# Routing logits gathered in one PSUM bank by a shifted weight matrix, slot constants made a stage earlier

## The chip, the core and the metric

The kernel runs on one core of one Trainium2 chip. A core has five engines with queues of their own: PE (TensorE, matmuls; its weight loads are listed apart as PEld), DVE (VectorE), ACT (ScalarE), POOL (GpSimd) and SP (SyncE, which here only starts transfers). They meet at semaphores. Matmul results go to PSUM, eight banks of 128 rows x 512 floats; all else lies in SBUF. The metric is the device time of one execution in microseconds, as the median of several runs.

## The reference

16 batches; a sequence has T = 272 positions (144 from the image, 128 of text) of 128 channels, in float32. Cut to what matters here:

```python
h = concat(tokenise(x), txt)                       # [16, 272, 128]
h = h + state_space_block(layernorm(h))            # ends in y*silu(z) @ out_w, residual, layernorm
x = layernorm(h).reshape(N, 128)                   # N = 16*272 = 4352
logits = x @ Wr                                    # [N, 8 experts]
probs = softmax(logits, axis=0)                    # over all N positions, for each expert
vals, idx = top_k(probs.T, 1024)                   # 1024 positions for each expert
out_e = gelu(x[idx] @ W1 + b1) @ W2 + b2
h = h + zeros.at[idx].add(vals * out_e)
```

## The kernel before

The kernel has four stages. The first three end with a `fence`: each of PE, ACT, DVE and POOL drains, raises `stage_done[k]`, and waits until all four have done so. They are the start stage (tokens, first layernorm, input projection), the scan stage, and the **block stage**; the fourth part is the routing of positions to experts and then the expert network, which runs without a fence between them.

**Block stage** (`block_pe`, `block_act`, `block_dve`, `block_pool`). Channels lie on the 128 rows, positions along them; a batch is one step. Each engine walks through turns; in turn i it does its steps for batch i minus a lag that is written beside each step. For a batch: PE projects z (`z`, L1281, four matmul passes in all, since float32 takes two passes a matmul); ACT takes exp, log, exp of it (`z_e` L1308, `z_l` L1314, `z_s` L1318); DVE multiplies (`gate`, L1330), after which PE may overwrite the z bank of that parity two batches later; POOL multiplies by y (`gate_y`, L1357); PE projects (`outproj`, L1289); DVE adds the residual (L1342); a layernorm `norm1` runs over PE, DVE and ACT; DVE applies its affine part (L1337); POOL adds it to the saved h (`add`, L1352); a second layernorm `norm2` leaves the router's input in `xn`; and `logits` (L1296) multiplies it by the router's weights `wr_s`, 128 x 8. The result is 8 rows (the experts) x 272 in bank 7; ACT copies it to `lg`, which lies in the buffer `dt` (L1322), and PE may then write the bank again.

`pipelined` writes the first turns out, the middle ones as a loop of two turns with registers for the batch number, and the last ones out again. The loop begins at turn (largest lag of that engine) + 2, rounded up to even: turn 10 on PE, ACT and DVE, 8 on POOL. There are 23 turns on PE.

At the stage's start SP reads h back from DRAM into `work` (L1790, `h_back`). POOL waits for it ahead of all its turns (L1358), though only `add` reads it, and that step comes first in turn 6.

**Routing.** The search wants 128 rows (expert, batch) x 272, so SP moves each expert's row of `lg` to 16 rows of `lgr` by eight transfers (`route_sync`, L1413), each raising `lg_moved`. SP then starts the load of `w1` (4 MB with `w2`, into `dt`), waits for `lg_moved`, starts `w2`, and enters a loop that stores rows of x and h to DRAM (`group_store`, L1452). Meanwhile POOL copies groups of 512 positions (`group_cp`, L1429), PE transposes them (`group_mm`, L1437), ACT evicts them (`group_ev`, L1446). DVE makes the constants that the slot numbers need (L1555 to L1564, each waiting for the one before), waits for `lg_moved`, and takes the maximum of each row (L1566). PE, which has first the transposes of group 0 in its queue, turns that column into a row (L1484). After a softmax of four short steps the threshold of every expert is searched in 15 steps (L1586 to L1597), in each of which DVE counts and PE sums (L1495); PE does a group's transposes between two steps. ACT writes the probabilities to DRAM by three transfers (L1533), loads the table for gelu (L1535) and goes on with evictions. The expert network follows the search.

The lines on which the hand-over rests:

```python
L1411  def route_sync(sp):
L1412      for e in range(E):
L1413          sp.dma_start(lgr[e * B:(e + 1) * B, :], lg[e:e + 1, :, :]).then_inc(lg_moved, 16)
...
L1358  pool.wait_ge(h_back, 16)
L1359  pipelined(pool, (add, 6), (gate_y, 2))
```

## Time and profile before

| | |
|---|---|
| median of three runs | 740.6 us (735.58, 740.6, 743.42) |
| the profiled execution, its own time | 740.42 us |
| its span, first to last instruction | 738.4 us |
| busy: PE, DVE, ACT, POOL | 509.9, 448.5, 345.2, 314.6 us |
| block stage | about 355.1 to 458.5 us of the span |
| routing, to the end of the search's last step | about 458.5 to 513.5 us |
| expert network's last part, POOL busy | 151.20 us of the last 200 |

The span is the time that the trace covers; the execution's own time is 2.0 us longer. No engine is busy throughout: the time is a sum of stretches, each with a chain of its own, and a stretch is read in the timeline at its own place. In a timeline a row is one instruction, or several of one line in a row (x4), with the time of the first and the length of all; what stands in brackets is how long the engine was idle before and who ended that. PEld rows are the weight loads. SPq and ACTq rows are the queue's own work, such as starting a transfer.

### The profile page before, as it was taken

How to read it: one execution, taken by the hardware profiler on the slowest of the kernel's cores; microseconds unless marked ns; L12 is line 12 of the kernel's file. 1: busy time of each engine (PE TensorE's matmuls, PEld its weight loads, DVE VectorE, ACT ScalarE, POOL GpSimd, SP SyncE). 2: the span in 40 equal slices, each digit the busy share in tenths (PEclk: the TensorE clock that was granted, in tenths of full speed). 3: DMA queues.
4: the chain of work that ended last, by engine and by line, in shares of the span. 5: the costliest groups of instructions: out<-in, count | busy, mean ns of one | idle time of the engine just before them, and what ended most of it. 6: DMA issues, size and time to landing. Idle time of an engine off the chain costs nothing.

```text
span 738.4 us, 7954 instructions
## 1 busy us (share of the span) xinstructions
PE 509.9 (69%) x1998; PEld 323.8 (44%) x1999; DVE 448.5 (61%) x1032; ACT 345.2 (47%) x694; POOL 314.6 (43%) x261
## 2 busy tenths in 40 slices
PE   3999887661454365688688885355798879788781
PEld 2766554430222222233355542244475647465551
DVE  0379999977999989994255654556544343334110
ACT  1689999872343314452688874131123132323230
POOL 3000000001656546954233431121558878887875
PEclk9999999885555559999999998555899999999997
DMA  5313452426220306500300000833122323333323
GB/s 176 118 51 88 134 145 71 182 91 204 125 80 34 115 29 227 194 32 1 122 1 0 0 1 3 268 114 106 57 30 44 41 45 41 49 41 45 41 37 28
DMA packets 45953, 59.29 MB, mean 80 GB/s; under 512 B 10295, under 2 KB 38765, under 8 KB 45149
## 3 DMA queue, kind: packets, MB, share of 16 engines
q1 hardware_dynamic: 27808, 40.00, 16.4%
q0 software_dynamic: 12976, 17.99, 11.9%
q10 hardware_dynamic: 5132, 0.89, 0.7%
q8 instruction: 14, 0.23, 0.1%
q14 instruction: 23, 0.18, 0.1%
HBM read 38.25 MB, written 20.47 MB: 80 GB/s over the span
## 4 chain that ended last, share of the span: by engine, by line
PE 21%; POOL 20%; issue 18%; DVE 18%; ACT 12%; DMA 8%; SPq 1%; ACTq 1%; DVEq 0%; POOLq 0%
POOL out L1671 9%; POOL work L1661 4%; DVE work L1027 3%; PE psum L1710 2%; PE psum L229 2%; PE psum L1281 2%; DMA out<-work 2%; PE psum L1641 2%; DMA work<-x_rows,work 2%; DVE psum L1003 2%; DVE xs L1591 2%; PE psum L481 2%; ACT work L510 1%; ACT psum L875 1%; ACT work L246 1%
## 5 line engine op out<-in xcount | busy, mean ns | idle before, releaser
L1671 POOL DMA_INDIRECT out<-xs,work x64 | 100.8, 1574 | 27.8 <-issue 18.9
L1152 POOL TENSOR_TENSOR work<-dtx,work 128x544 f32<-128x544 f32 x16 | 20.3, 1270 | 173.2 <-DMA work<-bc_head 173.2
L1748 ACT ACTIVATE xs<-psum,vec 128x512 f32<-128x512 f32 x64 | 43.9, 687 | 102.8 <-PE psum L1700 101.2
L1648 DVE TENSOR_SCALAR_CACHE_REDUCE work<-psum,work 128x272 f32<-128x272 f32 x64 | 32.1, 501 | 86.9 <-PE psum L1641 86.8
L1661 POOL DMA_INDIRECT work<-x_rows,work x64 | 61.8, 966 | 30.4 <-issue 16.8
L1710 PEld LDWEIGHTS psum<-dt,xs 128*128 128x128 f32 x512 | 68.1, 209 | 3.2 <-issue 0.5
L1710 PE MATMUL psum<-dt,xs 128*128 128x128 f32 x512 | 68.2, 292 | 0.1
L808 PE MATMUL psum<-work,ident 128*128 128x272 f32 x64 | 34.9, 701 | 42.2 <-POOL work L1173 42.2
L881 ACT ACTIVATE psum<-first,vec 128x544 f32<-128x544 f32 (+1 forms) x28 | 24.9, 888 | 81.3 <-DVE first L1013 81.3
L1700 PE MATMUL psum<-work,dt 128*128 128x512 f32 x128 | 59.8, 593 | 0.8 <-DVE work L1651 0.8
L1641 PE MATMUL psum<-work 128*128 128x273 f32 x128 | 42.3, 426 | 10.6 <-DVE work L1631 9.3
L1013 DVE TENSOR_TENSOR_SCAN first<-work,psum 128x544 f32<-128x544 f32 (+1 forms) x28 | 48.0, 1715 | 1.0
L1027 DVE TENSOR_TENSOR_SCAN work<-psum,work 128x544 f32<-128x544 f32 (+1 forms) x28 | 47.4, 1694 | 0.1
L808 PEld LDWEIGHTS psum<-work,ident 128*128 128x128 f32 x64 | 18.8, 323 | 58.3 <-POOL work L1173 54.6
L560 DVE SCALAR_TENSOR_TENSOR xs<-work,convw_s,xs 128x272 f32<-128x272 f32 (+1 forms) x96 | 40.9, 494 | 3.0 <-ACT xs L519 3.0
L235 PE MATMUL psum<-work,meanm 128*128 128x272 f32 x96 | 32.9, 425 | 11.4 <-ACT work L241 10.4
L332 PE MATMUL psum<-xs,wdt 128*128 128x272 f32 (+1 forms) x128 | 35.6, 426 | 7.0 <-DVE work L407 6.5
L1763 DVE TENSOR_TENSOR xs<-psum,xn 128x512 f32<-128x512 f32 x16 | 11.1, 692 | 42.7 <-PE psum L1710 42.7
L1641 PEld LDWEIGHTS psum<-work 128*128 128x128 f32 x128 | 22.6, 203 | 30.2 <-issue 22.5
L1352 POOL TENSOR_TENSOR work<-work,dt 128x272 f32<-128x272 f32 (+1 forms) x16 | 12.2, 763 | 53.5 <-DVE dt L1337 53.5
L255 DVE TENSOR_TENSOR xn<-work,psum 128x272 f32<-128x272 f32 (+1 forms) x32 | 13.9, 434 | 31.3 <-PE psum L229 31.3
L332 PEld LDWEIGHTS psum<-xs,wdt 128*128 128x128 f32 x128 | 26.2, 208 | 14.7 <-issue 8.5
(231 smaller groups left out, 1185.9 us busy)
## 6 DMA issues: line engine op xcount, KB each, us to landing
first<-patches_in SPq DMA_DIRECT2D x16, 432.0 KB, 3.3
dt<-w_in SPq DMA_DIRECT2D x2, 2048.0 KB, 9.6
dt_tab<-dt SPq DMA_DIRECT2D x16, 255.0 KB, 3.3
dt_tab<-dtx SPq DMA_DIRECT2D x16, 255.0 KB, 3.8
work<-bc_tab SPq DMA_DIRECT2D x8, 510.0 KB, 6.7
h_save<-work SPq DMA_DIRECT2D x1, 2176.0 KB, 7.8
work<-bc_head SPq DMA_DIRECT2D x2, 1088.0 KB, 10.7
work<-h_save SPq DMA_DIRECT2D x1, 2176.0 KB, 8.6
```

What stands on the lines that cost most here:

```text
L235: pe.matmul(bank[6][:, 0:T], meanm[:, :], self.sqb[s], start=True, stop=True).then_inc(self.var, 1)
L332: mm = nc.tensor.matmul(bank[(4, 7)[h]][:, 0:T], wdt[:, k, h * P:(h + 1) * P], both(xs, b)[:, k, :], start=(k == 0), stop=(k == NH - 1))
L560: a = nc.vector.scalar_tensor_tensor(to, x_k, tap, to, ALU.mult, ALU.add)
L808: mm = nc.tensor.matmul(bank[6 + h][:, 0:B * HEAD], ident[:, :], x.log_half(s_w[x.w], h), start=False, stop=(x.k == NS - 1))
L1013: nc.vector.tensor_tensor_scan(x.flat(s_L[x.L]), x.flat(s_mask), x.flat(psU), 0.0, ALU.mult, ALU.add).then_inc(S["logsum"], 1)
L1027: nc.vector.tensor_tensor_scan(x.flat(s_w[x.w]), x.flat(psA), x.flat(s_w[x.w]), 0.0, ALU.mult, ALU.add).then_inc(S["state"], 1)
L1641: nc.tensor.matmul(slot_bank(i)[:, 0:T + 1], reach[u % 2][:, j * P:(j + 1) * P], diff, start=True, stop=True).then_inc(C["mm"], 1)
L1661: pool.indirect_dma_start(gath[u % 3][:, j, :], None, x_rows, bass.IndirectOffsetOnAxis(ap=idx[:, i:i + 1], axis=0)).then_inc(gathered[u % ...
L1671: pool.indirect_dma_start(out, bass.IndirectOffsetOnAxis(ap=idx[:, i:i + 1], axis=0), oute[u % 2][:, j, :], None, compute_op=ALU.add).then ...
L1700: nc.tensor.matmul(bank[f][:, 0:UNIT], w1_s[:, u // 2, f * P:(f + 1) * P], xe[u % 2], start=True, stop=True).then_inc(M["hid"], 1)
L1710: mm = nc.tensor.matmul(bank[5 + u % 2][:, j * P:(j + 1) * P], hid[u % 2][:, f, j * P:(j + 1) * P], w2_s[:, u // 2, f * P:(f + 1) * P], st ...
L1748: nc.scalar.activation(hid[u % 2][:, f, :], bank[f][:, 0:UNIT], ACT.Gelu, bias=vec[:, V_B1 + u // 2 * FT + f:V_B1 + u // 2 * FT + f + 1]). ...
```

## The change

- A widened router matrix `wr_w`, 128 x 144 floats, is zeroed, and the 8 columns of `wr_s` are put 16 apart. Batch b's matmul takes the 128 columns from 16 - b on as weights, so that expert e of batch b falls on row 16e + b and all other rows get zeros added; all 16 batches accumulate in bank 7. The evictions by ACT, `lg`, `route_sync` and `lg_moved` go. The maximum (DVE) and the exponential (ACT) read the bank itself. `w2` is loaded without a wait.
- PE writes out all turns of the block stage (`unrolled`): the weights' offset and the first and last flag differ with b.
- ACT's largest lag is now 6, so its loop begins at turn 8.
- The slot constants are made by DVE at the start of the block stage, before its first turn, in the buffer `first`, which the scan leaves free; the widened matrix is made there too.
- POOL's wait for `h_back` moves into `add` of batch 0.

```diff
+def unrolled(eng, *steps):
+    for i in range(B + max(g for _, g in steps)):
+        for body, g in steps:
+            if 0 <= i - g < B:
+                body(i - g, (i - g) % 2)
...
-        lg = view(dt[:, :, :, :].rearrange("p b h t -> p (b h t)"), B * T, B, T, rows=E)
+        wr_w = m.take(P + B)
+        logit = bank[7][:, 0:T]
...
             def logits(b, s):
                 pe.wait_ge(norm2.out, b + 1)
-                freed(pe, lg_ev, b, 1)
-                nc.tensor.matmul(bank[7][0:E, 0:T], wr_s[:, :], row(xn, b), start=True, stop=True).then_inc(lg_mm, 1)
-            pipelined(pe, (norm1.pe_mean, 5), (outproj, 4), (z, 0), (norm2.pe_mean, 6), (norm1.pe_var, 5),
+                if b == 0:
+                    pe.wait_ge(wr_wide, 2)
+                nc.tensor.matmul(logit, wr_w[:, B - b:B - b + P], row(xn, b), start=(b == 0),
+                                 stop=(b == B - 1))
+            unrolled(pe, (norm1.pe_mean, 5), (outproj, 4), (z, 0), (norm2.pe_mean, 6), (norm1.pe_var, 5),
                       (logits, 7), (norm2.pe_var, 6))
...
-            def logits(b, s):
-                act.wait_ge(lg_mm, b + 1)
-                nc.scalar.copy(row(lg, b), bank[7][0:E, 0:T]).then_inc(lg_ev, 1)
             pipelined(act, (norm1.act_square, 5), (z_s, 1), (z_e, 0), (norm2.act_square, 6), (norm1.act_rstd, 5),
-                      (z_l, 0), (logits, 7), (norm2.act_rstd, 6))
+                      (z_l, 0), (norm2.act_rstd, 6))
...
         def block_dve(dve):
+            made(1, nc.vector.tensor_copy(lane_no, lane[:, 0:1]))
...
+            made(8 + TPU, nc.vector.tensor_scalar(slot_no, slot_no, lane_no, None, ALU.add))
+            nc.vector.memset(wr_w, 0.0).then_inc(wr_wide, 1)
+            dve.wait_ge(wr_wide, 1)
+            nc.vector.tensor_copy(wr_w[:, B:B + P].rearrange("p (e b) -> p e b", b=B)[:, :, 0], wr_s[:, :]).then_inc(
+                wr_wide, 1)
...
             def add(b, s):
+                if isinstance(b, int) and b == 0:
+                    pool.wait_ge(h_back, 16)
                 pool.wait_ge(aff_ok, b + 1)
...
-            pool.wait_ge(h_back, 16)
             pipelined(pool, (add, 6), (gate_y, 2))
...
-            nc.scalar.activation(prob, lgr, ACT.Exp, bias=col(C_NEG), accum_out=col(C_SUM)).then_inc(rt_act, 1)
+            nc.scalar.activation(prob, logit, ACT.Exp, bias=col(C_NEG), accum_out=col(C_SUM)).then_inc(rt_act, 1)
...
-            made(1, nc.vector.tensor_copy(lane_no, lane[:, 0:1]))
...
-            dve.wait_ge(lg_moved, 16 * E)
-            did(nc.vector.tensor_reduce(col(C_MAX), lgr, AX.X, ALU.max))
+            did(nc.vector.tensor_reduce(col(C_MAX), logit, AX.X, ALU.max))
...
             sp.wait_ge(stage_done[2], 4)
-            route_sync(sp)
             sp.dma_start(w1_s, w1).then_inc(w_in, 16)
-            sp.wait_ge(lg_moved, 16 * E)
             sp.dma_start(w2_s, w2).then_inc(w_in, 16)
             rows_sync(sp)
```

How the change moves instructions stands in each engine's queue. In these lists `first`, `work`, `dt` and the like are the buffers; the names before the arrow are written, those behind it read. Line numbers of the changed kernel are 8 to 23 higher.

DVE at the start of the block stage, before (L1330 is `gate`, L1342 the residual, L255 a layernorm's subtraction):

```order
L755 UNCONDITIONAL_BRANCH
L1330 SCALAR_TENSOR_TENSOR dtx<-psum,vec,work 128x272 x6
L1342 SCALAR_TENSOR_TENSOR dt<-psum,vec,xn 128x272
L1330 SCALAR_TENSOR_TENSOR dtx<-psum,vec,work 128x272 x2
L255 TENSOR_TENSOR dt<-dt,psum 128x272
L1342 SCALAR_TENSOR_TENSOR dt<-psum,vec,xn 128x272
```

and now:

```order
L1338 CAST first<-lane 128x1
L1339 TENSOR_SCALAR first<-first 128x1
L1340 TENSOR_SCALAR first<-lowx,first 128x128
L1341 TENSOR_TENSOR first<-ident,first 128x128
L1342 MEMSET first 128x1
L1344 TENSOR_SCALAR first<-lowx 128x128 x4
L1345 TENSOR_SCALAR first<-lowx 128x16
L1346 TENSOR_SCALAR first<-lowx 128x64
L1347 TENSOR_SCALAR first<-first 128x64
L1349 MEMSET work 128x144
L1351 COPY work<-wr_s 128x8
L1357 SCALAR_TENSOR_TENSOR dtx<-psum,vec,work 128x272 x6
```

Eleven rows (fourteen instructions) stand ahead of the first gate (now L1357), the last two of which make the widened matrix.

PE, a turn's first half in the loop of the block stage, before (L229 a layernorm's mean, L1289 `outproj`, L1281 `z`; REGISTER_ALU and ISA rows work out addresses and counts):

```order
L94 REGISTER_ALU
L229 ISA
L229 MATMUL psum<-dt,meanm 128x272
L1286 REGISTER_ALU
L1289 ISA
L1289 MATMUL psum<-dtx,outw_s 128x272
L1289 ISA
L1289 MATMUL psum<-dtx,outw_s 128x272
L94 REGISTER_ALU
L1281 ISA
L1281 MATMUL psum<-xn,inw_s 128x272 x2
```

and the same turn now, written out to its end (L237 mean, L1298 `outproj`, L1290 `z`, L243 variance, L1306 `logits`):

```order
L237 MATMUL psum<-dt,meanm 128x272
L1298 MATMUL psum<-dtx,outw_s 128x272 x2
L1290 MATMUL psum<-xn,inw_s 128x272 x2
L237 MATMUL psum<-work,meanm 128x272
L243 MATMUL psum<-work,meanm 128x272
L1306 MATMUL psum<-xn,work 128x272
L243 MATMUL psum<-work,meanm 128x272
```

The register rows are gone from PE, and `logits` writes 128 rows.

SP from the end of the scan stage into the routing stage, before (L1790 reads h back, L1413 is `route_sync`):

```order
L771 DMA work<-bc_tab 128x1020 x4
L1790 DMA work<-h_save 128x4352
L1413 DMA xs<-dt 16x1x272 x8
L1793 DMA dt<-w_in 128x4096
L1795 DMA dt<-w_in 128x4096
L1461 UNCONDITIONAL_BRANCH
```

and now:

```order
L779 DMA work<-bc_tab 128x1020 x4
L1798 DMA work<-h_save 128x4352
L1800 DMA dt<-w_in 128x4096
L1801 DMA dt<-w_in 128x4096
L1484 UNCONDITIONAL_BRANCH
```

Nothing stands any more between the end of the block stage and the two weight loads (now L1800 and L1801).

## Rows read from the trace of the kernel before

**Rows 1.** Chain of waits, 350 to 384 us: start us, us, what.

```profile
355.14 8.62 DMA work<-h_save
...
363.92 1.34 POOL dtx L1357
```

**Rows 2.** Timeline, start of the block stage: start us, us, engine, line, operation.

```profile
358.83 0.91 DVE L1330 SCALAR_TENSOR_TENSOR dtx<-psum,vec,work 128x272 f32<-128x272 f32 x2 [17.26 <-ACT work L1318]
...
361.02 0.87 ACT L1308 ACTIVATE work<-psum,nvec 128x272 f32<-128x272 f32 x2 [0.17 <-PE psum L1281]
...
363.29 0.91 DVE L1330 SCALAR_TENSOR_TENSOR dtx<-psum,vec,work 128x272 f32<-128x272 f32 x2 [1.50 <-ACT work L1318]
...
364.74 0.66 ACT L1318 ACTIVATE work<-work 128x544 f32<-128x544 f32 x1
...
368.73 0.87 ACT L1308 ACTIVATE work<-psum,nvec 128x272 f32<-128x272 f32 x2 [3.34 <-PE psum L1281]
```

**Rows 3.** Windows: us; busy of PE, PEld, DVE, ACT, POOL; PEclk; DMA; GB/s.

```profile
365.00:366.00 1.00, 0.70 (x3) 0.62 (x4) 0.00 (x0) 0.39 (x1) 1.00 (x2) 0.98 0.00 0
...
367.00:368.00 1.00, 1.00 (x3) 0.69 (x3) 1.00 (x3) 0.00 (x0) 0.83 (x1) 0.50 0.00 0
```

**Rows 4.** Chain of waits, whole span: z projections of four turns.

```profile
380.16 1.18 PE psum L1281 x4
385.38 1.18 PE psum L1281 x4
...
401.64 1.18 PE psum L1281 x4
407.27 1.16 PE psum L1281 x4
```

**Rows 5.** Timeline: the gate of one written-out turn, and of one loop turn.

```profile
379.20 0.90 DVE L1330 SCALAR_TENSOR_TENSOR dtx<-psum,vec,work 128x272 f32<-128x272 f32 x2
...
400.58 0.90 DVE L1330 SCALAR_TENSOR_TENSOR dtx<-psum,vec,work 128x272 f32 x2
```

**Rows 6.** By source line, weight loads: duration ns min/median/max, first and last start.

```profile
L1296 PEld LDWEIGHTS psum<-xn,wr_s x32: 85/87/95, 382.7 to 457.0; 128*8 128x8 f32 x32
...
L235 PEld LDWEIGHTS psum<-work,meanm x12: 186/190/190, 439.3 to 450.1; 128*128 128x128 f32 x12
```

**Rows 7.** Timeline, end of the block stage and start of the routing stage.

```profile
458.08 0.38 ACT L1322 COPY dt<-psum 8x272 f32<-8x272 f32 x1 [1.64 <-PE psum L1296]
458.52 5.03 SPq L1413 DMA_DIRECT2D xs<-dt  x8
...
458.93 0.15 DVE L1555 CAST work<-lane 128x1 f32<-128x1 bf16 x1
...
459.46 0.60 POOL L1429 COPY work<-work 128x512 f32 x1
...
459.63 0.58 DVE L1558 TENSOR_TENSOR work<-ident,work 128x128 f32<-128x128 f32 x1
459.66 1.94 PE L1437 MATMUL psum<-ident,work 128*128 128x128 f32 x8 [1.61 <-POOL work L1429]
...
462.53 0.25 DVE L1564 TENSOR_SCALAR work<-work 128x64 f32<-128x64 f32 x1
...
465.31 0.43 DVE L1566 TENSOR_REDUCE xs<-xs 128x1 f32<-128x272 f32 x1 [2.53 <-DMA xs<-dt]
...
465.81 0.37 PE L1484 MATMUL psum<-ident,xs 128*1 128x128 f32 x1 [4.21 <-DVE xs L1566]
```

**Rows 8.** Timeline, routing stage to its fourth search step.

```profile
463.59 0.58 SPq L1793 DMA_DIRECT2D dt<-w_in  x1
...
471.49 7.84 ACTq L1533 DMA_DIRECT2D x_rows<-work  x2
...
479.36 1.28 ACT L1535 ACT_TABLE_LOAD   x1 [8.06 <-issue]
...
481.29 1.11 PE L1437 MATMUL psum<-ident,work 128*128 128x128 f32 x4 [3.56 <-ACT work L1446]
```

More of the change, by code:

```diff
@@ L1387, in build_program @@
         probs_t = m.take(KB, B, E)
[L1388 removed]
         reach = m.two(UNIT)
[L1390 removed]
         counted = m.take(T)
[L1392 to L1395 removed]
+        iota = view(first, 0, UNIT)
+        next_row, to_diff = (view(first, UNIT + i * P, P) for i in range(2))
+        slot_no, found = (view(first, UNIT + 2 * P + i * TILES, TILES) for i in range(2))
+        unit_no, unit_base = (view(first, UNIT + 2 * P + 2 * TILES + i * UNITS, UNITS) for i in range(2))
+        lane_no, lane_next = (view(first, UNIT + 2 * P + 2 * TILES + 2 * UNITS + i, 1) for i in range(2))
+        diff = view(first, UNIT + 2 * P + 2 * TILES + 2 * UNITS + 2, T + 1)
         idx = m.take(TILES, dtype=I32)
```

40 lines of the change are left out of this document (15 added, 25 removed).

## The prediction

> **What bounds the kernel now.** The chain of waits was read first, since no engine is busy throughout, and then the timeline at the two places where the chain goes through something that the change touches. The reader is to see two waits for transfers in it. At the start of the block stage the chain is a transfer, and then POOL [rows 1]: the read-back of h starts at 355.14, takes 8.62, and only then does POOL's first `gate_y` run, at 363.92. At the end of the block stage eight transfers of the logits are started one after the other for 5.03 us, the maximum waits for the last of them, and PE's transpose of that maximum begins at 465.81, 7.35 us after ACT's last eviction ended (458.08 + 0.38 = 458.46) [rows 7]. Between these lie some 20 turns that repeat every 5.2 to 5.6 us [rows 4], and behind them the search and the expert network, in which the change edits nothing.
>
> **The change part by part.** The sum is made against the profiled execution's own time, 740.42 us; the median of the runs is 0.2 higher, and the three runs spread over 8 us.
>
> *POOL's wait moved into `add`.* Why it costs time: PE's queue has `outproj` of batch 0 ahead of z of batch 4, `outproj` needs `gate_y`, and so ACT's z work stops. ACT had finished with batch 3 at 364.74 + 0.66 = 365.40 and began batch 4 at 368.73, after 3.34 us of idle time [rows 2]. Without the wait `gate_y` of batch 0 can follow the first gate (358.83 + 0.91 = 359.74), takes 1.34 [rows 1] and ends long before PE reaches `outproj`. What is late next is the gate two batches back: ACT's batch 2 began at 361.02, 1.28 after the end of gate 0, so batch 4 can begin 1.28 after the end of gate 2 (363.29 + 0.91 = 364.20), at 365.48, with ACT free at 365.40. That is 3.25 us earlier, and all later turns follow on it. The wait itself, now in front of `add` of batch 0, is over by then: the transfer has landed at 363.76, and `add` comes in turn 6.
>
> *The constants at the start of the block stage.* They took from 458.93 to 462.53 + 0.25 = 462.78, 3.85 us [rows 7]; the fill and the spread of the widened matrix are new, and I set them at 0.25 each by the nearest row (462.53). They begin when the stage opens, near 355.2, end near 359.6, and what is queued behind them on DVE is the first gate, at 358.83 before [rows 2]: 0.77 late at most, and 0 at least, since the gate's input was ready only just before 358.83. One of them took 0.58 while a POOL copy ran (459.46 + 0.60) [rows 7]; POOL has nothing to do at the start of the block stage. I take 0.45, so that the start of the stage gains 3.25 - 0.45 = 2.8 us. The Trainium skill, page "SBUF — State Buffer", section "Who interferes with whom", says that a DVE instruction with two SBUF inputs and a POOL instruction that reads SBUF block each other; the row agrees with that, and by it the delay would be 0.45, without it 0.77, a sum of -7.9 or -7.6.
>
> PE's clock fell from 0.98 to 0.50 of full speed, to 1.2 GHz, after PE's wait in that stretch [rows 3]. PE now waits less, in more pieces. If it falls all the same, z of batch 4, 1.18 us at full speed [rows 4], takes up to twice that, and the gain is 1.6 instead of 2.8.
>
> *Turns written out on PE.* A written-out turn lasts 385.38 - 380.16 = 5.22 us and a loop turn 407.27 - 401.64 = 5.63 [rows 4], 0.41 more. z follows the gate of its turn by 0.06 in the one (379.20 + 0.90 = 380.10 to 380.16) and by 0.16 in the other (400.58 + 0.90 = 401.48 to 401.64) [rows 4, 5]; that 0.10 is PE's own, and the rest lies between DVE and ACT, which keep their loops. Six turns lose 0.10: -0.6. ACT's loop begins two turns earlier, which costs at most 2 x 0.31; I take 0.2. Together -0.4, between -2.5 (all of 0.41 six times) and +0.6.
>
> *Wider logits.* A weight load of 8 columns took 87 ns, one of 128 columns 190 [rows 6]: 0.10 more, two for each batch, of which the second can lie under the first pass. In the turns PE waits for the gate anyway [rows 5], which hides it; in the last two batches there is no z left and PE is on the path: +0.2. Between 0 and 16 x 2 x 0.10 = 3.3. The 15 earlier evictions by ACT are removed without effect, since ACT idles in each turn; the last one, 0.38, stood on the path [rows 7]: -0.4.
>
> *The hand-over to the search.* 7.35 us lay between the end of the last eviction and the transpose of the maximum. DVE can now take the maximum at once, with the constants out of its way, but PE's queue has the transposes of group 0 in front, which end at 459.66 + 1.94 = 461.60 [rows 7], 3.14 after the eviction, and their POOL copies start with the stage as before. So 7.35 - 3.14 = 4.2 us go, not the whole: -4.2.
>
> *The weight loads and the fourth search step.* The loads start at once instead of at 463.59 [rows 8], 5.1 us earlier. Before, ACT was held while it started the probabilities' transfers, until 471.49 + 7.84 = 479.33, then loaded its table (479.36 + 1.28), and PE, with a search step queued behind the group's transposes, had waited 3.56 us for ACT's eviction when it went on at 481.29 [rows 8]. ACT's own start there moves by 4.2. If what holds it is the queue that the loads fill, its end moves by 5.1: 0 to -0.9, taken as -0.3.
>
> The sum: -2.8 - 0.4 + 0.2 - 0.4 - 4.2 - 0.3 = -7.9, which is 732.5 us. With all terms at their best (-3.25, -2.5, 0, -0.4, -4.2, -0.9) it is 729.2, at their worst (-1.6, +0.6, +3.3, -0.4, -4.2, 0) 738.1.
>
> **Rivals.** *The search resumes no earlier than before.* The fourth step hangs on ACT's transfers, not on DVE [rows 8]. If these end when they did, counted from the stage's end, the 4.2 and 0.3 are lost there: 737.0. For it speaks PE's long idle time in that row; against it that both ends of that wait, the loads and the softmax, begin earlier.
>
> *The weight loads are not hidden.* Each batch pays 0.21: 735.6 instead of 732.5. For it speaks that a load took twice as long with 128 columns; against it the idle time of PE in the turns. The Trainium skill, page "TensorE: Matmul & The Clock Gate", section "LDWEIGHTS (loading the stationary operand)", speaks against the change: a load's time goes with its columns, at 1.2 a nanosecond. By it 128 columns cost an estimated 100 ns more than 8; the rows agree, with 103.
>
> *No gain at the start.* Something else holds `outproj` or z there, such as DVE behind its constants for 3 us more than I count: 735.3.
>
> *Slower: the clock stays down in the block stage.* It fell in the startup [rows 3]. The place is the turns after it; a turn has 18 passes on PE, and a pass of z takes 1.18 / 4 = 0.295 [rows 4], so a turn at half clock costs up to 18 x 0.295 = 5.3 us more. From two such turns on the change loses (10.6 against 7.9): 743, and more with each. Against it: the clock came back before, with the same work queued.
>
> **How the numbers follow.** Forecast 0.72, search held 0.10, no gain at the start 0.08, loads not hidden 0.07, clock down 0.03. The predicted time is 732.5. About 1%, 7.4 us, is what a measurement of this kernel can tell from no change. The forecast's bounds reach to both sides of it: some 0.50 of the 0.72 lies beyond 7.4, and 0.22 within, to which the three middle cases add 0.25. So 0.50 faster, 0.47 the same, 0.03 slower. The range, 729 to 738, is set by the bounds and holds the three middle cases.
>
> **What would show it.** In the changed profile: ACT's fifth z exponential near 366 instead of 368.73, and no fall of the clock near 366; the first gate between 358.8 and 359.6; loop turns near 5.5; the logits' matmul 0.1 longer at the end alone; the transpose of the maximum about 3.1 us after the stage opens, straight behind the transposes of group 0; the fourth step's wait no longer than before; and the expert network as long as it was. It is wrong if the search's steps end as late as they did, if the turns lengthen, or if the expert network takes back what came before it.

## The result, and the profile of the changed kernel

The changed kernel takes 731.38 us (median of four runs, 726.87 to 739.06), the kernel before in the same comparison 740.85 (four runs, 735.58 to 743.42). The ratio is 0.9858, with a 95% interval of 0.9819 to 0.9896; it leaves out the run of 739.06, which counts as a slow one. The interval lies wholly below 1, so the gain, 1.0 to 1.8%, is clear of the spread of the runs, and just beyond the 1% that the prediction took for the least that can be told. The profiled execution of the changed kernel took 732.45 us with a span of 730.7, against 740.42 and 738.4.

For the comparison the span is cut at landmarks, each the start of one instruction: the read-back of h (SP), the z projections of batches 6 and 15 (PE), SP's first transfer behind the block stage, the search's first step and the threshold that ends its fourth (DVE), the first scan of the slot numbers (DVE), and the expert network's first gather (POOL). Lengths in us; "sum" runs from the read-back to the gather, "rest" from the gather to the end of the span.

| kernel | read-back at | to z 6 | to z 15 | to stage end | to step 1 | to 4th threshold | to scan | to gather | sum | rest | span |
|---|---|---|---|---|---|---|---|---|---|---|---|
| before | 355.14 | 19.80 | 49.10 | 34.48 | 11.59 | 12.55 | 32.17 | 8.29 | 167.98 | 215.28 | 738.4 |
| changed | 354.31 | 17.69 | 48.80 | 34.84 | 7.27 | 11.44 | 32.17 | 8.28 | 160.49 | 215.90 | 730.7 |
| forecast of the difference | | -2.8 | -0.4 | -0.2 | -4.2 | -0.3 | 0 | 0 | -7.9 | 0 | |
| difference | -0.83 | -2.11 | -0.30 | +0.36 | -4.32 | -1.11 | 0.00 | -0.01 | -7.49 | +0.62 | -7.7 |

**Start of the block stage.** Timeline of the changed kernel; the first row is a landmark, L1357 is `gate`, L1319 `z_e`, L1290 `z`, L1298 `outproj`.

```profile
354.31 0.32 SPq L1798 DMA_DIRECT2D work<-h_save  x1
...
355.01 0.29 DVE L1341 TENSOR_TENSOR first<-ident,first 128x128 f32<-128x128 f32 x1
...
356.72 0.20 DVE L1346 TENSOR_SCALAR first<-lowx 128x64 f32<-128x64 bf16 x1
...
357.51 0.17 DVE L1351 COPY work<-wr_s 128x8 f32<-128x8 f32 x1
...
357.92 0.91 DVE L1357 SCALAR_TENSOR_TENSOR dtx<-psum,vec,work 128x272 f32<-128x272 f32 x2 [0.23 <-ACT work L1329]
...
358.88 4.30 PE L1290 MATMUL psum<-xn,inw_s 128*128 128x272 f32 x8 [2.45 <-DVE dtx L1357]
...
362.98 2.02 PE L1298 MATMUL psum<-dtx,outw_s 128*128 128x272 f32 x4
...
366.19 0.86 ACT L1319 ACTIVATE work<-psum,nvec 128x272 f32<-128x272 f32 x2 [0.72 <-PE psum L1290]
```

The constants and the widened matrix end at 357.68, and the first gate begins at 357.92, after a wait of 0.23 for ACT, not for the constants. That is 3.61 after the read-back's start; before it was 358.83 - 355.14 = 3.69 [rows 1, 2]. So the constants delay nothing. PE no longer waits for the transfer: `outproj` runs at 362.98, and ACT's fifth exponential begins 11.88 after the read-back, where it was 13.59 [rows 1, 2]. But the eight passes of z at 358.88 took 4.30, 0.54 each, where four took 1.18 at full speed [rows 4]. The windows of the same stretch show why (columns as in [rows 3]):

```profile
355.00:360.00 5.00, 2.55 (x10) 1.73 (x9) 3.15 (x13) 4.86 (x9) 0.69 (x1) 0.85 0.97 359
360.00:363.00 3.00, 3.00 (x8) 1.81 (x7) 0.91 (x2) 1.85 (x5) 1.98 (x2) 0.50 0.35 148
363.00:366.00 3.00, 3.00 (x10) 2.30 (x9) 1.87 (x5) 2.41 (x5) 1.34 (x1) 0.61 0.00 0
366.00:369.00 3.00, 3.00 (x15) 2.47 (x14) 1.35 (x4) 2.78 (x7) 1.35 (x1) 1.00 0.00 0
...
445.00:455.00 10.00, 5.64 (x16) 2.87 (x14) 2.88 (x7) 3.50 (x8) 0.76 (x1) 0.78 0.01 2
```

PE's granted clock lies at 0.50, 1.2 GHz, from before 360 to after 363; it fell after PE's wait of 2.45, some six microseconds earlier in the stage than before [rows 3]. That does not show that the change brought the fall forward: in a second trace of the kernel before (x12, below) it fell as early as here.

**The turns.** PE's timeline, z of three successive turns in the part where DVE and ACT run their loops:

```profile
398.76 1.18 PE L1290 MATMUL psum<-xn,inw_s 128*128 128x272 f32 x4
404.29 1.18 PE L1290 MATMUL psum<-xn,inw_s 128*128 128x272 f32 x4 [0.17 <-DVE dtx L1357]
409.78 1.18 PE L1290 MATMUL psum<-xn,inw_s 128*128 128x272 f32 x4
```

A turn lasts 5.51 (half of 409.78 - 398.76), against 5.63 in [rows 4].

**End of the block stage and hand-over** (L1306 `logits`, L1574 the maximum, L1460 the transposes of group 0, L1507 the transpose of the maximum, L1594 the first step):

```profile
450.63 1.26 PE L1306 MATMUL psum<-xn,work 128*128 128x272 f32 x2 [0.88 <-DVE xn L269]
...
454.31 1.27 PE L1306 MATMUL psum<-xn,work 128*128 128x272 f32 x2 [1.51 <-DVE xn L269]
455.64 0.34 SPq L1800 DMA_DIRECT2D dt<-w_in  x1
...
456.05 0.44 DVE L1574 TENSOR_REDUCE xs<-psum 128x1 f32<-128x272 f32 x1
...
456.78 1.94 PE L1460 MATMUL psum<-ident,work 128*128 128x128 f32 x8 [1.19 <-POOL work L1452]
...
458.51 0.42 PE L1507 MATMUL psum<-ident,xs 128*1 128x128 f32 x1
...
462.91 0.16 DVE L1594 TENSOR_TENSOR xs<-xs,steps 128x3 int32<-128x3 int32 x1 [0.26 <-DVE xs L1585]
```

The maximum is ready at 456.49, and its transpose waits in PE's queue behind the eight transposes of group 0. It begins 2.87 after the stage's end; it was 465.81 - 458.52 = 7.29 [rows 7]. Of those 7.29 the transfers and the constants have gone, and the transposes are the new limit.

**The fourth search step** (L1556 ACT's start of the probabilities' transfers, L1558 its table load, L1602 the fourth threshold):

```profile
464.28 6.73 ACTq L1556 DMA_DIRECT2D x_rows<-work  x2
...
471.04 1.28 ACT L1558 ACT_TABLE_LOAD   x1 [6.96 <-issue]
...
472.98 1.12 PE L1460 MATMUL psum<-ident,work 128*128 128x128 f32 x4 [2.44 <-ACT work L1469]
...
474.35 0.16 DVE L1602 SCALAR_TENSOR_TENSOR xs<-psum,xs 128x3 f32<-128x3 f32 x1 [1.74 <-PE psum L1518]
```

ACT is held 6.73 instead of 7.84, and PE waits 2.44 for it instead of 3.56 [rows 8].

### The profile page after: what moved, and what is told of

Its sections match the earlier page's. It is cut to its first block and busy times, and to the rows that moved or that the text cites. A ratio compares the mean times of both kernels' runs of the same rounds, so it can differ in the third digit from the quotient of the medians.

```text
span 730.7 us, 7864 instructions
## 1 busy us (share of the span) xinstructions
PE 513.2 (70%) x1998; PEld 327.9 (45%) x1999; DVE 447.3 (61%) x1034; ACT 340.3 (47%) x678; POOL 314.9 (43%) x261
## 5 line engine op out<-in xcount | busy, mean ns | idle before, releaser
L1656 DVE TENSOR_SCALAR_CACHE_REDUCE work<-psum,first 128x272 f32<-128x272 f32 x64 | 32.0, 500 | 87.6 <-PE psum L1649 87.6
L1649 PE MATMUL psum<-first,work 128*128 128x273 f32 x128 | 43.1, 433 | 10.2 <-DVE work L1639 8.9
L243 PE MATMUL psum<-work,meanm 128*128 128x272 f32 x96 | 32.6, 422 | 11.4 <-ACT work L249 10.4
L1649 PEld LDWEIGHTS psum<-first,work 128*128 128x128 f32 x128 | 22.7, 204 | 30.1 <-issue 22.2
L340 PEld LDWEIGHTS psum<-xs,wdt 128*128 128x128 f32 x128 | 25.8, 204 | 15.2 <-issue 9.2
L1181 POOL TENSOR_TENSOR work<-work 128x544 f32<-128x544 f32 x16 | 19.9, 1243 | 28.3 <-ACT first L898 28.3
```

The source lines that it names most:

```text
L340: mm = nc.tensor.matmul(bank[(4, 7)[h]][:, 0:T], wdt[:, k, h * P:(h + 1) * P], both(xs, b)[:, k, :], start=(k == 0), stop=(k == NH - 1))
L1649: nc.tensor.matmul(slot_bank(i)[:, 0:T + 1], reach[u % 2][:, j * P:(j + 1) * P], diff, start=True, stop=True).then_inc(C["mm"], 1)
L1656: nc.vector.tensor_scalar(counted, at[:, 0:T], slot_no[:, i:i + 1], None, ALU.is_le, ALU.add, accum_out=found[:, i:i + 1]).then_inc(C["cou ...
```

## The experiments

The numbers of the stretches stand in this table, for all runs that follow. Beside each span stands the time of its execution.

| kernel | read-back at | to z 6 | to z 15 | to stage end | to step 1 | to 4th threshold | to scan | to gather | sum | rest | span (time) |
|---|---|---|---|---|---|---|---|---|---|---|---|
| x1_wait_alone | 357.86 | 17.14 | 49.11 | 34.85 | 11.59 | 12.36 | 32.18 | 8.29 | 165.52 | 215.62 | 739.0 (740.76) |
| x2_pe_unrolled | 350.10 | 21.42 | 48.56 | 35.59 | 11.58 | 12.62 | 32.16 | 8.31 | 170.24 | 215.76 | 736.1 (737.86) |
| x3_wide_alone | 352.12 | 19.71 | 49.11 | 35.28 | 11.59 | 12.63 | 32.17 | 8.30 | 168.79 | 216.39 | 737.3 (739.29) |
| x4_const_back | 358.38 | 17.72 | 48.81 | 34.85 | 9.08 | 11.62 | 32.17 | 8.29 | 162.54 | 215.28 | 736.2 (737.96) |
| x5_max_first | 356.33 | 17.73 | 48.81 | 34.86 | 6.64 | 11.99 | 32.14 | 8.29 | 160.46 | 216.01 | 732.8 (734.5) |
| x6_loads_in_pieces | 353.79 | 17.71 | 48.79 | 34.86 | 7.26 | 10.38 | 32.15 | 8.28 | 159.43 | 215.18 | 728.4 (730.1) |
| x7_all_written_out | 358.39 | 17.73 | 47.02 | 35.06 | 7.28 | 13.50 | 32.17 | 8.28 | 161.04 | 215.77 | 735.2 (736.94) |
| x8_dummies | 350.23 | 16.06 | 48.82 | 33.79 | 6.53 | 11.99 | 32.16 | 8.28 | 157.63 | 215.44 | 723.3 (725.03) |
| x9_together | 361.31 | 16.08 | 47.00 | 33.60 | 6.54 | 10.38 | 32.19 | 8.28 | 154.07 | 215.92 | 731.3 (733.05) |
| x10_softmax_first | 354.60 | 16.08 | 47.00 | 33.62 | 5.03 | 10.38 | 32.18 | 8.28 | 152.57 | 215.13 | 722.3 (724.09) |
| x11_after_again | 356.28 | 17.73 | 48.81 | 34.87 | 7.27 | 11.21 | 32.17 | 8.29 | 160.35 | 216.17 | 732.8 (734.57) |
| x12_before_again | 358.64 | 20.30 | 49.10 | 34.74 | 11.58 | 12.38 | 32.17 | 8.30 | 168.57 | 215.69 | 742.9 (744.88) |

The first column moves between 350.1 and 361.3 for kernels that are alike up to there, while a stretch behind it, between the two traces of one kernel, moves by 0.5 at most. A single time of one run therefore says little here; a theory is judged by its stretch. In x6, x9 and x10 SP's first transfer behind the block stage is a row store that waits for the transposes; there the stage's end is taken as DVE's first instruction behind the stage less 0.09, the distance of the two in the changed kernel.

**One part of the change at a time, on the kernel before.** *x1_wait_alone*: POOL's wait in `add` of batch 0, nothing else.

```diff
             def add(b, s):
+                if isinstance(b, int) and b == 0:
+                    pool.wait_ge(h_back, 16)
                 pool.wait_ge(aff_ok, b + 1)
...
-            pool.wait_ge(h_back, 16)
             pipelined(pool, (add, 6), (gate_y, 2))
```

> The kernel before with one edit: POOL's wait for the read-back of h stands in front of the add of batch 0 instead of in front of all turns. Theory: that wait alone is the gain at the start, and the constants that the changed kernel puts there cost nothing, so the stretch from the opening of the block stage (SP's read-back) to the z projection of batch 6, 19.80 us before and 17.69 in the changed kernel, is 17.4 to 17.9 here; all later stretches as before. Rival: the constants cost the changed kernel about 0.5 us, so this stretch is 17.2 or less here. Second rival: something else than the wait gave the gain, and it stays at 19.8.

Measured: 17.14 to z of batch 6, 2.66 less than before, and the stretches behind it within 0.4 of those before. So the wait alone gives the gain at the start. The number is the one that the first rival had: it is 0.55 better than in the changed kernel, which has the constants besides. The rival's cause is not borne out, since x4, below, does without the constants and has 17.72. What tells the two apart is the clock: here it lies low for a shorter time, and is back by 366, 8.1 after this run's read-back, as its windows show (the changed kernel has 0.50 and 0.61 between 5.7 and 11.7 after its own):

```profile
363.00:366.00 3.00, 3.00 (x8) 1.86 (x8) 0.91 (x2) 1.80 (x4) 2.60 (x2) 0.57 0.54 229
366.00:369.00 3.00, 2.19 (x11) 1.49 (x10) 1.32 (x3) 2.91 (x6) 0.94 (x2) 1.00 0.00 0
```

*x2_pe_unrolled*: PE's turns written out, nothing else.

```diff
-            pipelined(pe, (norm1.pe_mean, 5), (outproj, 4), (z, 0), (norm2.pe_mean, 6), (norm1.pe_var, 5),
+            unrolled(pe, (norm1.pe_mean, 5), (outproj, 4), (z, 0), (norm2.pe_mean, 6), (norm1.pe_var, 5),
                       (logits, 7), (norm2.pe_var, 6))
```

> The kernel before with one edit: PE's turns of the block stage are written out, DVE, ACT and POOL keep their loops. Theory: only PE's own 0.10 us a turn goes, so the stretch from z of batch 6 to z of batch 15 is 49.10 - 0.6 = 48.5 us. Rival: PE's register work is behind all of the 0.41 us by which a loop turn is longer, and the stretch is 46.6 us.

Measured: 48.56 for the nine turns, 0.54 less than before, near PE's own 0.10 for each of six turns. The changed kernel has 48.80; the 0.24 between them lies in the two turns behind z of batch 8, which last 5.39 and 5.44 there and 5.23 and 5.36 here. They are the two that ACT already loops there and still writes out here, so I put the 0.24 down to ACT's earlier loop; no run has that alone. The 21.42 ahead of it is the clock again, not the turns, of which none is a loop turn there: it fell early and stayed at 0.50 while PE ran without a pause, as this window of the run shows:

```profile
361.00:364.00 3.00, 3.00 (x7) 2.17 (x7) 1.10 (x3) 0.28 (x1) 2.21 (x2) 0.50 0.00 0
```

*x3_wide_alone*: the widened matrix, with one position for all batches; the 8 rows of the experts are evicted and moved as before.

```diff
...
-                nc.tensor.matmul(bank[7][0:E, 0:T], wr_s[:, :], row(xn, b), start=True, stop=True).then_inc(lg_mm, 1)
+                if isinstance(b, int) and b == 0:
+                    pe.wait_ge(wr_wide, 2)
+                nc.tensor.matmul(bank[7][:, 0:T], wr_w, row(xn, b), start=True, stop=True).then_inc(lg_mm, 1)
...
```

(DVE fills the matrix at the start of the block stage, by two instructions.)

> The kernel before with one edit: the logits' weights are padded with zeros to 128 columns and the product fills 128 rows of the bank, of which the first 8 are evicted as before. Theory: the longer weight loads lie under PE's wait for the gate, so z of batch 6 to z of batch 15 stays at 49.1 us within 0.1, and only the stretch from z of batch 15 to the end of the stage (34.48 us) grows, by 0.1 to 0.7. Rival: each batch pays 0.2 us, so that the first stretch is 50.7 to 51.0 us.

Measured: 49.11 for the turns (49.10 before) and 35.28 for the end of the stage (34.48), 0.80 more and so a little beyond the theory's 0.7. Against the two other traces with the old logits and the same loops on PE, x1 (34.85) and x12 (34.74), it is 0.43 and 0.54 more. The weight loads of this run, grouped by line and shape, and three of its matmuls in PE's timeline, all of the last batches:

```profile
L1299 PEld LDWEIGHTS psum<-xn,work 128*128 128x128 f32 x32 | 5.2, 203 | 16.8 <-DVE xn L261 10.4 <-issue 6.4
```

```profile
441.92 0.73 PE L1299 MATMUL psum<-xn,work 128*128 128x272 f32 x2 [0.42 <-DVE xn L261]
...
450.78 1.28 PE L1299 MATMUL psum<-xn,work 128*128 128x272 f32 x2 [0.88 <-DVE xn L261]
...
454.47 1.27 PE L1299 MATMUL psum<-xn,work 128*128 128x272 f32 x2 [1.51 <-DVE xn L261]
```

A load takes 203 ns on average, over twice the 87 of [rows 6], and costs nothing in the turns, where PE waits for `xn` in front of it (0.60 at 401.24). At the end most of the loss is the clock: 1.28 for what takes 0.73 at full speed. The kernel before also ends its block stage at a low clock (0.58 from 454 to 458.5), but there the fall comes behind the last logits matmul but one.

**One part undone.** *x4_const_back*: the changed kernel with the constants (not the widened matrix) made at the start of the routing stage again.

```diff
         def block_dve(dve):
...
-            made(1, nc.vector.tensor_copy(lane_no, lane[:, 0:1]))
...
-            made(8 + TPU, nc.vector.tensor_scalar(slot_no, slot_no, lane_no, None, ALU.add))
...
             did(nc.vector.memset(ones_t, 1.0))
...
+            made(1, nc.vector.tensor_copy(lane_no, lane[:, 0:1]))
...
+            made(8 + TPU, nc.vector.tensor_scalar(slot_no, slot_no, lane_no, None, ALU.add))
```

> The changed kernel with one edit undone: the slot constants are made in the routing stage again, ahead of the maximum; the widened matrix is still made at the start of the block stage. Theory: they stand in front of the maximum on DVE for 3.2 to 3.9 us, which is longer than the transposes of group 0 that hold PE, so that from the end of the block stage to the first search step it takes 9.0 to 9.6 us instead of 7.27. Rival: PE's transposes of group 0 cover them, and it stays at 7.3. The start of the block stage stays as it is in the changed kernel, 17.7 us, by the theory; if the constants delayed it there, it is 17.2 here.

Measured: 9.08 to step 1, 1.81 more than the changed kernel, and 17.72 to z of batch 6, the same. So moving the constants earns 1.8 of the 4.3 at the hand-over and costs nothing at the stage's start. Its timeline shows them between the stage's end and the maximum:

```profile
460.54 0.29 DVE L1565 TENSOR_SCALAR first<-lowx,first 128x128 f32<-128x128 bf16 x1
460.86 0.58 DVE L1566 TENSOR_TENSOR first<-ident,first 128x128 f32<-128x128 f32 x1
...
463.17 0.56 DVE L1571 TENSOR_SCALAR first<-lowx 128x64 f32<-128x64 bf16 x1
...
464.05 0.44 DVE L1574 TENSOR_REDUCE xs<-psum 128x1 f32<-128x272 f32 x1
...
464.55 0.37 PE L1493 MATMUL psum<-ident,xs 128*1 128x128 f32 x1 [1.72 <-DVE xs L1574]
```

The second and the third of these take 0.58 and 0.56 here, while POOL copies run, and took 0.29 and 0.20 in the changed kernel, where POOL was idle. The first takes 0.29 beside such a copy too, as it did without (354.69).

**What holds the search now.** *x5_max_first*: the transpose of the maximum ahead of PE's transposes of group 0.

```diff
-            for i in range(EARLY_G):
-                for a in "xh":
-                    group_mm(pe, a, i)
             pe.wait_ge(rt_dve, 2)
             nc.tensor.transpose(bank[4][0:1, 0:P], col(C_MAX), ident[:, :]).then_inc(rt_pe, 1)
+            group_mm(pe, "x", 0)
             mm(bank[5][:, 0:1], rowx[:, :], ident[0:1, 0:1], 4)
+            group_mm(pe, "h", 0)
```

> The changed kernel with one edit: in PE's queue the transpose of the maximum stands in front of the transposes of group 0, of which those of x follow it and those of h follow the next small matmul. Theory: the hand-over is now held by PE's queue alone, so from the end of the block stage to the first search step it takes 7.27 - 1.8 = 5.5 us (5.2 to 5.9); ACT, which evicts group 0 ahead of the exponential, is then near the path. Rival: ACT's evictions of group 0, which wait for the moved transposes, hold the exponential, and the stretch stays at 7.0 to 7.5 us.

Measured: step 1 comes at 6.64, between the two theories; it is 0.63 earlier, and the fourth threshold 0.55 later behind it; the sum, 160.46, is that of the changed kernel. Timeline rows of this run:

```profile
461.55 0.59 ACT L1469 COPY work<-psum 128x512 f32<-128x512 f32 x1 [0.91 <-PE psum L1460]
462.03 0.49 ACT L1542 ACTIVATE xs<-psum,xs 128x272 f32<-128x272 f32 x1
...
465.75 7.28 ACTq L1555 DMA_DIRECT2D x_rows<-work  x2
```

ACT's exponential stands behind its evictions of group 0, so that only part of the gain comes through, and ACT is then held 7.28 instead of 6.73: the end of the hold stands still, at 473.03, 15.3 after SP's first load in this run (457.72). In the changed kernel it is 471.01 - 455.64 = 15.4, and in the kernel before 479.33 - 463.59 = 15.7 [rows 8].

*x6_loads_in_pieces*: the two weight loads cut into eight pieces each, one of each in every turn of SP's loop of row stores.

```diff
             with sp.Fori(0, NG) as i:
                 group_store(sp, i)
+                for dst, src in ((w1_s, w1), (w2_s, w2)):
+                    sp.dma_start(dst[:, bass.ds(i, 1), :], src[:, bass.ds(i, 1), :]).then_inc(w_in, 16)
...
-            sp.dma_start(w1_s, w1).then_inc(w_in, 16)
-            sp.dma_start(w2_s, w2).then_inc(w_in, 16)
```

> The changed kernel with one edit: the two 2 MB loads of the expert weights are cut into eight pieces each, one pair of pieces behind each group's row stores in SP's loop. Theory: ACT's start of the probabilities' transfers was held by the queue that the loads fill, so that it takes under 2 us instead of 7.2, the fourth search step no longer waits, and from the first search step to the threshold of the fourth it takes 10.3 us instead of 11.44 (12.55 before). Rival: the starts of these transfers take their time by themselves, and the stretch stays at 11.4. Second rival: the pieces delay the row stores between them, and the search waits at later steps: the search takes longer than its 31.09 us from the fourth threshold on.

Measured: 10.38 to the fourth threshold, 1.06 less, the other stretches unchanged and the expert network not later (215.18 for the rest). Timeline:

```profile
459.58 1.00 SPq L1488 DMA_DIRECT2D dt<-w_in  x2
...
463.79 2.10 ACTq L1559 DMA_DIRECT2D x_rows<-work  x2
...
465.91 1.28 ACT L1561 ACT_TABLE_LOAD   x1 [2.32 <-issue]
...
467.17 1.09 PE L1460 MATMUL psum<-ident,work 128*128 128x128 f32 x4
```

ACT is held 2.10 instead of 6.73 (under 2 was expected), and PE's transposes no longer wait for it. Nothing of ACT's own transfers was changed: it was SP's loads that held them.

**Two costs of the block stage.** *x7_all_written_out*: the changed kernel with the turns of ACT, DVE and POOL written out as well.

```diff
-            pipelined(act, (norm1.act_square, 5), (z_s, 1), (z_e, 0), (norm2.act_square, 6), (norm1.act_rstd, 5),
+            unrolled(act, (norm1.act_square, 5), (z_s, 1), (z_e, 0), (norm2.act_square, 6), (norm1.act_rstd, 5),
                       (z_l, 0), (norm2.act_rstd, 6))
```

(and the same for DVE and POOL.)

> The changed kernel with one edit: DVE, ACT and POOL also write out all turns of the block stage. Theory: what is left of a loop turn's extra time lies on DVE and ACT, so that every turn takes the 5.22 us of a written-out one and the stretch from z of batch 6 to z of batch 15 falls from 48.80 to 9 x 5.22 = 47.0 us. Rival: PE's wider logits or the instructions' fetching hold the turns at 5.4 to 5.5, and it stays above 48.3.

Measured: 47.02 for the turns, 1.78 less than in the changed kernel; two turns of PE's timeline are 5.23 apart, and a written-out turn lasted 5.22 in [rows 4]. But the fourth threshold comes 2.06 later behind step 1 than in the changed kernel (13.50), more than the turns gain:

```profile
397.02 1.18 PE L1290 MATMUL psum<-xn,inw_s 128*128 128x272 f32 x4
402.25 1.19 PE L1290 MATMUL psum<-xn,inw_s 128*128 128x272 f32 x4
...
466.85 8.79 ACTq L1556 DMA_DIRECT2D x_rows<-work  x2
```

The hold ends 17.4 after SP's first load here (458.19), as in x4; in the nine other traces with whole loads it is 15.2 to 15.8. Why the loads hold ACT two microseconds longer in these two is open. So it is a longer hold that takes this run's gain. A hold of the usual length would not: the loads begin at the stage's end, so that what the block stage gains moves the hold's end too, as x8 shows next, which keeps its 2.7.

*x8_dummies*: the changed kernel with matmuls on PE whose result nobody reads, seven among the first z projections and nine in PE's turns 17 to 21 (of 0 to 22).

```diff
                 mm.then_inc(z_mm, 1)
+                for _ in range({1: 5, 2: 2}.get(b, 0)):
+                    nc.tensor.matmul(bank[5][:, 0:T], inw_s[:, 0:P], row(xn, 0), start=True, stop=True)
...
+            def warm(b, s):
+                for _ in range({11: 1, 12: 1, 13: 2, 14: 2, 15: 3}.get(b, 0)):
+                    nc.tensor.matmul(bank[2][:, 0:T], inw_s[:, 0:P], row(xn, 0), start=True, stop=True)
...
-                      (logits, 7), (norm2.pe_var, 6))
+                      (logits, 7), (norm2.pe_var, 6), (warm, 6))
```

> The changed kernel with PE kept busy in its waits by extra matmuls whose results nobody reads: seven of two passes in the first turns of the block stage, nine behind the last turns' variances. Theory: the granted clock then stays at 1.00 at the start of the block stage, where it was 0.50 from 360 to 365 us, and the stretch from the opening of the stage to z of batch 6 falls from 17.69 to about 16.6 us, the 3.25 us of gain that the timeline gave with the clock up; at the stage's end the stretch from z of batch 15 falls from 34.84 to 34.0 to 34.4 us. Rival: the clock did not cause the shortfall, or the extra matmuls delay the needed ones: 17.5 us or more.

Measured: 16.06 to z of batch 6 (17.69 without), 33.79 for the end of the stage (34.84), 6.53 to step 1 (7.27). The windows show the clock at 1.00 where the changed kernel has 0.50 and 0.61, and ACT's fifth exponential begins 10.3 after the read-back (350.23), instead of 11.88; the transposes of group 0 take 1.13 instead of 1.94:

```profile
356.00:359.00 3.00, 2.97 (x12) 1.83 (x11) 1.58 (x4) 2.91 (x6) 1.91 (x2) 1.00 0.31 130
359.00:362.00 3.00, 2.77 (x13) 2.31 (x13) 2.01 (x6) 2.82 (x7) 1.82 (x2) 1.00 0.00 0
```

```profile
360.49 0.86 ACT L1324 ACTIVATE work<-psum,nvec 128x272 f32<-128x272 f32 x2
...
450.04 1.13 PE L1465 MATMUL psum<-ident,work 128*128 128x128 f32 x8 [1.19 <-POOL work L1457]
```

So the clock cost the changed kernel 1.6 at the start, 1.0 at the end and 0.7 at the hand-over. The first two stay in the sum; of the third the fourth threshold gives back 0.55 (11.99).

**Together.** *x9_together* is x6, x7 and x8 in one kernel. *x10_softmax_first* adds the edit of x5, with ACT's exponential in front of its evictions of group 0:

```diff
-            for i in range(EARLY_G):
-                group_ev(act, i)
             act.wait_ge(rt_dve, 5)
             nc.scalar.activation(prob, logit, ACT.Exp, bias=col(C_NEG), accum_out=col(C_SUM)).then_inc(rt_act, 1)
+            for i in range(EARLY_G):
+                group_ev(act, i)
```

> The changed kernel with three of the edits that the runs showed to pay, together: the turns of every engine written out, matmuls without use that keep PE's clock at the start and the end of the block stage, and the weight loads cut into eight pieces each between the row stores. If the terms add up: 16.1 us from the read-back of h to z of batch 6, 47.0 from there to z of batch 15, 33.8 to the end of the stage, 6.5 to 7.3 to the first search step, 10.4 to the fourth threshold, the rest as it was: 154.3 to 155.0 us from the read-back to the first gather, against 160.5 in the changed kernel and 168.0 before, a ratio near 0.98. The rival: ACT's start of the probabilities' transfers is held by the row stores as well as by the loads, and what the block stage gains is given back there, as when the turns alone were written out: the fourth threshold after 12 to 13.5 instead of 10.4, 156.5 to 158 in all.

> The run before this one, with the maximum's transpose ahead of the transposes of group 0 on PE, and ACT's exponential ahead of the evictions of group 0. If nothing holds ACT's transfers any more once the loads are in pieces, the first search step comes 0.6 to 1.3 us earlier than there (5.6 to 6.4 us after the stage's end), and the fourth threshold keeps its distance of 10.4 from it. The rival: the distance to the fourth threshold grows by what the first step gains, since the row stores or the evictions of group 0 that now come later hold it; then the two together are as long as in the run before this one.

Measured for x9: the terms add up, 154.07, a little under the 154.3 expected at best; the fourth threshold keeps its 10.38, so that with the loads in pieces the gain of the turns is not lost there, as it was in x7. Its median is 727.2 us (six runs) against 743.85 (eleven runs of the kernel before), ratio 0.9797 (0.9749 to 0.9845). The ratios of x9, x10 and x11 are estimates from the single runs; the plain quotients of the medians are 0.9776, 0.9760 and 0.9847. For x10: step 1 comes at 5.03, 1.51 earlier than in x9 and more than either theory had, and the distance to the fourth threshold stays. Its timeline:

```profile
453.99 0.49 ACT L1548 ACTIVATE xs<-psum,xs 128x272 f32<-128x272 f32 x1 [4.01 <-DVE xs L1588]
...
457.70 4.03 ACTq L1563 DMA_DIRECT2D x_rows<-work  x2
```

ACT is held longer again, 4.03, but no longer so long that PE waits. Median 725.98 (724.07 to 727.17, six runs), ratio 0.9777 (0.9731 to 0.9824): its interval lies wholly below 1, and its runs spread over 3 us only. Its distance from the changed kernel has no interval of its own; the stretches give 160.49 - 152.57 = 7.9 us, and in the same comparison the changed kernel's six runs (x11, below) lie between 729.61 and 736.02, all above those of x10, with a median 6.5 us higher.

**The two kernels again.** *x11_after_again* is the changed kernel, *x12_before_again* the kernel before, both as they are.

> The changed kernel once more, to tell its own gain from the spread of the runs. If what the stretches show is all of it, the stretches from the read-back of h to the first gather are 160.5 us long again, within 0.5, and the ratio to the kernel before comes out near 0.990, 7.5 of 740 us (0.986 to 0.993). The rival: the changed kernel also reaches the block stage earlier, by some 2 us, by something that the edits do there; then the ratio is again near 0.986, and the read-back starts near 352 to 354.

> The kernel before once more, for a second trace of it. Two comparisons of the changed kernel gave some 10 us, and the stretches of one trace each 7.5. If the trace of before was a typical one, the stretches from the read-back of h to the first gather take 168.0 us again, within 0.5, and the rest of the difference lies ahead of the read-back. The rival: the clock in the start of the block stage falls at a point that changes from run to run, and the trace of before was a good one; then the read-back to z of batch 6 takes 20.5 to 21.5 instead of 19.8, and the sum is 169 to 170.

Measured: the changed kernel 732.49 against 743.85, ratio 0.9862 (0.9811 to 0.9913), sum 160.35. The sum is the theory's. The ratio lies at the theory's lower end, where the rival had it, but the rival's earlier read-back did not come: it starts at 356.28, not near 352 to 354. The kernel before: sum 168.57, with 20.30 to z of batch 6, between what the two theories had. Windows at its start:

```profile
358.00:363.00 5.00, 2.10 (x8) 1.44 (x8) 0.67 (x2) 4.21 (x7) 0.00 (x0) 0.98 0.67 238
363.00:366.00 3.00, 2.71 (x6) 1.71 (x7) 1.15 (x3) 1.80 (x4) 0.00 (x0) 0.50 0.81 345
```

The clock is down by 363, some 4 after the read-back (358.64), as in the changed kernel, and stays at 0.50 until past 372; in the first trace of the same kernel it was down from 366 to past 369 only. So the place of the fall differs between two traces of one kernel. With the fall in the same place in both, the change gains 20.30 - 17.73 = 2.57 at the start.

The two pairs of traces differ by 7.5 and 8.2 us in these stretches, 1.0 to 1.1%, while both comparisons of times give 1.4%. Both intervals hold 8.2 us (0.989). The read-back starts at 354.31 and 356.28 in the changed kernel, 355.14 and 358.64 before, and between 350.10 and 361.31 in the others, in no order of their edits. Whether something of the remaining 2 to 3 us is real was not settled.

## Why the prediction was right

The time on record, 732.5 us, was met by a median of 731.38, and its sum of -7.9 by -7.49 in the stretches. The mechanism came as foretold at the wait, the turns and the hand-over; three sizes were off, by +0.7, +0.6 and -0.8, and that these nearly cancel is luck. The medians lie 9.5 apart; the 2 us beyond the stretches were not forecast. Point by point:

- *POOL's wait and the constants, -2.8.* Measured -2.11, and -2.57 between the second traces of both kernels: right in sign and cause (x1: the wait alone gives 2.66), too large by 0.7 or 0.2. Two steps of this term were off, in opposite directions. The delay of 0.45 by the constants did not come: they were done 0.23 before the first gate could run (x4: the same 17.7 without them). And the assumption that the clock holds failed; it fell, which the text had as the lower bound, 1.6. With the clock held (x8) the gain is 19.80 - 16.06 = 3.74, above the 3.25 that the first wait alone was to give. The sign "near 366" for ACT's fifth exponential was met at 366.19, but 0.83 of that is the earlier read-back. With this stretch the rival of no gain at the start falls too.
- The page "SBUF — State Buffer" of the Trainium skill, section "Who interferes with whom", by which a DVE instruction with two SBUF inputs waits for a POOL instruction that reads SBUF: the trace agrees, 0.58 with POOL's copies and 0.29 without. It says the same of a `tensor_scalar` in a mode that takes both ports. Of the two `tensor_scalar` rows in x4 one fits that, 0.56 against 0.20, and one does not, 0.29 in either case; no row shows which of them runs in such a mode.
- *Turns, -0.4.* Measured -0.30, and its two parts apart: -0.54 by PE (x2; the term had -0.6) and +0.24 by what I put down to ACT's earlier loop (the term had +0.2). The best end, 0.41 in each of six turns, needs all engines written out: x7, 2.08 less than before.
- *Wider logits, +0.2, and last eviction, -0.4.* Measured +0.36 for both instead of -0.2, and +0.13 between the second traces. The eviction's 0.4 went: 35.28 with it in x3, 34.84 without it in the changed kernel. What was mis-sized is the load's term, 0.4 to 0.8 by x3, but not by the loads in the turns, which the turns hide: the clock was at 0.78 in the stage's last part, and x8, which holds it, has 33.79 for this stretch, 0.7 under the kernel before, whose clock is low there too (0.58 from 454 to 458.5).
- The rival of weight loads that are not hidden falls with x3's 49.11. The Trainium skill's rule in "TensorE: Matmul & The Clock Gate", section "LDWEIGHTS (loading the stationary operand)", that a load's time goes with its columns, agrees with 203 against 87 ns. In the turns nobody waited for it.
- *Hand-over, -4.2.* Measured -4.32, and by the way foretold: the transpose stands straight behind the transposes of group 0.
- *Fourth step, -0.3.* Measured -1.11, just beyond its bound of -0.9. The bound's own mechanism was the right one: the hold ends a nearly fixed time after the loads begin (15.7 and 15.4), the loads began 5.1 earlier and step 1 only 4.3. x6 shows that it is the loads. The middle value was chosen with no row for it; the bound would have been the better choice. So the rival of a search that is held falls for this change, and decides for the next: what x5 gained behind the loads' start, the fourth threshold gave back. (x7's gain went by a longer hold, the cause of which is open.)

The clock rival falls: the clock did drop, but it was back some 11 after the read-back. Its price was too high as well. Some six microseconds of half clock at the start, more than a turn, cost 1.6, where the rival had up to 5.3 for a turn. PE waits in the turns, and a slower PE may first use that up; no run shows this by itself.

## What to carry to other kernels

Find what stands behind a wait before counting the gain from removing it: here the transposes in PE's queue, not the transfers, were the limit of what the hand-over could give, and the forecast by queue order held to 0.1 us. A large load started early can hold another engine that only wants to start a small transfer; cut into pieces between the stores, it cost nothing and gave 1.1 us here, and gains ahead of that point stayed (x10). Where the whole time spreads over 8 us and the edit is worth 7, cut the traces at landmarks and compare stretches: between two traces of one kernel most repeated within 0.1 us. Take two traces of the kernel before as well: its stretch at the stage's start moved by 0.5, and the place where the clock falls by some 6.

## What the runs showed of the hardware that was not expected

- The moment at which PE changes its speed differs between runs of the same instructions, and part of the spread of the times is made of that. In the kernel's first 30 us, PE's timelines of the kernel before, the changed kernel and x9, whose code is the same there, show groups of twelve passes (L481, now L489) of 3.25 and of 1.74. The one is 1.87 times the other, much as at the block stage's start (0.54 against 0.295 a pass, 1.83), where the clock was at 0.50. But the profile gives the granted clock as 1.00 in these 30 us, so that half speed is here inferred from the passes alone. The first group at full speed begins at 22.37 and 17.75 in the first two, and the third is still at half speed at 23.77:

```profile
22.37 1.74 PE L481 MATMUL psum<-first 128*128 128x144 f32 x12
```

```profile
17.75 1.74 PE L489 MATMUL psum<-first 128*128 128x144 f32 x12
```

```profile
23.77 3.25 PE L489 MATMUL psum<-first 128*128 128x144 f32 x12
```

  The next group of x9, at 28.62, took 1.74. Two more groups at 3.25 than in the changed kernel are some 3 us, of the 7.0 by which x9's read-back starts later (361.31 against 354.31); where the rest arises was not followed. The Trainium skill says of this change of clock, in "TensorE: Matmul & The Clock Gate", section "What's actually happening", that it varies from run to run of one kernel; these rows agree, as far as it is the clock that they show.
- The place where the clock falls in the block stage is not set by the kernel alone: in the kernel before it fell near 366 in one trace, 11 after the read-back, and by 363 in the other, 4 after it; in the changed kernel 4 after it in both. What decides the place was not isolated; that work without use prevents the fall was (x8: 1.00 where the changed kernel has 0.50).
- Starting two transfers held ACT for 2.1 to 8.8 us, by what another engine had started before.
